# Which table row the empty places of an edge list gather, in a graph network kernel

**Trace summary.** The page is one execution under the profiler, slowest core; times in us unless marked ns, Lnnn a source line. Parts: engine busy times, 40 slices in busy tenths (PEclk is TensorE's granted clock), DMA queues, the critical chain, the costliest instruction groups (busy, mean ns, idle before and its releaser), DMA issues. The chain is left out here.

```text
span 2986.4 us, 44995 instructions
## 1 busy us (share of the span) xinstructions
PE 2271.7 (76%) x9602; PEld 1434.9 (48%) x9602; DVE 2208.6 (74%) x6988; ACT 1357.8 (45%) x3294; POOL 1814.8 (61%) x1841
## 2 busy tenths in 40 slices
PE   7999666776779978878783668888883688888970
PEld 3555344443444533333331456666661566666640
DVE  8999588777667668888887447777767377777777
ACT  2777610000014355555553366665551656566521
POOL 1777377777750057777772077777762377777732
PEclk6999778878769999999997768877776777787785
DMA  2333233333353433333332244444450444444431
GB/s 79 88 88 88 83 101 105 104 105 105 104 102 119 152 112 103 103 103 104 102 103 37 79 136 137 138 136 130 136 103 9 128 138 136 130 137 138 130 52 45
DMA packets 157445, 315.98 MB, mean 106 GB/s; under 512 B 34441, under 2 KB 97394, under 8 KB 157298
## 3 DMA queue, kind: packets, MB, share of 16 engines
q0 software_dynamic: 84992, 221.88, 29.1%
q1 hardware_dynamic: 70538, 90.60, 9.0%
q10 hardware_dynamic: 1768, 1.83, 0.2%
HBM read 257.77 MB, written 56.23 MB: 105 GB/s over the span
## 5 line engine op out<-in xcount | busy, mean ns | idle before, releaser
L865 POOL DMA_INDIRECT a_rows<-feature_table,by_src_take x832 | 802.0, 964 | 478.0 <-issue 232.4
L1466 POOL DMA_INDIRECT g_p_rows<-node_table,by_dst_take x832 | 789.1, 948 | 432.6 <-issue 244.6
L921 PE MATMUL a_bank<-a_rows,a_hots 128*128 128x256 f32 x1664 | 593.3, 460 | 196.0 <-DMA a_rows<-feature_table,by_src_take 107.1
L1672 PE MATMUL g_p_bank<-g_p_rows,g_p_hots 128*128 128x272 f32 x1664 | 634.0, 526 | 52.5 <-DVE g_p_rows L1504 30.8
L1495 DVE TENSOR_TENSOR acc<-acc,g_p_bank 128x272 f32 x832 | 358.6, 431 | 212.9 <-PE g_p_bank L1672 144.5
L921 PEld LDWEIGHTS a_bank<-a_rows,a_hots 128*128 128x128 f32 x1664 | 300.3, 215 | 446.2 <-issue 222.8
L1672 PEld LDWEIGHTS g_p_bank<-g_p_rows,g_p_hots 128*128 128x128 f32 x1664 | 380.2, 248 | 195.8 <-DVE acc L1495 81.9
L639 DVE TENSOR_TENSOR acc<-acc,a_bank 128x256 f32 x832 | 347.8, 418 | 101.7 <-PE a_bank L921 78.6
L616 DVE TENSOR_SCALAR a_hots<-col,by_src_local,weight 128x128 f32<-128x128 f32 x848 | 295.5, 350 | 96.0 <-issue 54.1
L1064 PE MATMUL f_py<-w_sb,f_ht 128*128 128x512 f32 (+1 forms) x800 | 323.2, 547 | 6.8 <-ACT f_ht L1032 6.8
L1504 DVE TENSOR_TENSOR g_p_rows<-g_p_rows,g_p_p_weights 128x512 f32<-128x512 f32 x416 | 281.4, 677 | 0.1
(11 more groups left out here) (381 smaller groups left out, 3441.8 us busy)
## 6 DMA issues: line engine op xcount, KB each, us to landing
feature_table<-f_y SPq DMA_DIRECT2D x50, 896.0 KB, 4.2
g_p_lists<-local_rows SPq DMA_DIRECT2D x52, 512.0 KB, 4.1
a_rows<-feature_table,by_src_take POOLq DMA_INDIRECT x832, 2.8
g_p_rows<-node_table,by_dst_take POOLq DMA_INDIRECT x832
node_table<-g_h SPq DMA_DIRECT2D x10, 660.0 KB, 3.4
w_sb<-in_L_gnn_conv_w SPq DMA_DIRECT2D x4, 896.0 KB, 8.8
sorted_codes<-code_i,dest POOLq DMA_INDIRECT x160
out<-x_sb SPq DMA_DIRECT2D x4, 640.0 KB
```

The costliest lines, as they stand in the source:

```text
L865: pool.indirect_dma_start(rows[:, c % RING, :], None, table, bass.IndirectOffsetOnAxis(ap=E.take[:, c:c + 1], axis=0)).then_inc(arrived[c ...
L921: pe.matmul(banks[u % len(banks)][:, 0:CH], hot[:, u % PAIR, :], rows[:, u, :], start=True, stop=True).then_inc(done, 1)
L1466: pool.indirect_dma_start(rows[:, c % SLOTS, 0:HROW], None, node_table, bass.IndirectOffsetOnAxis(ap=E.take[:, c:c + 1], axis=0)).then_inc ...
L1672: pe.matmul(banks[c % BANKS][:, 0:ACCW], hot[:, c % SLOTS, :], rows[:, c % SLOTS, :], start=True, stop=True).then_inc(summed, 1)
```

**Timings so far.**

- median of 3 runs: 2983.69 us (2982.64 to 2987.44)
- profiled execution: 2988.16 us, span 2986.4 us
- TensorE busy (matmul): 2271.7 us (76%)
- VectorE busy: 2208.6 us (74%)
- GpSimd busy: 1814.8 us (61%)
- ScalarE busy: 1357.8 us (45%)
- mean granted TensorE clock: 0.826
- gathers of the convolutions (L865): 832, 802.0 us busy
- gathers of the attention layers (L1466): 832, 789.1 us busy

**Reference program.**

```python
def graph_conv(x, row, col, etype, W):          # twice
    idx = row * 7 + etype
    s = segment_sum(x[col], idx)
    cnt = segment_sum(ones, idx)
    return (s / maximum(cnt, 1.0)[:, None]).reshape(N, 7 * C) @ W

def _gat_conv(x, src, dst, W, a_src, a_dst, b, heads, out_c):   # twice
    h = (x @ W).reshape(n, heads, out_c)
    s = einsum('nhc,hc->nh', h, a_src)
    d = einsum('nhc,hc->nh', h, a_dst)
    e = leaky_relu(s[src] + d[dst], 0.2)
    e = exp(e - segment_max(e, dst)[dst])
    alpha = e / (segment_sum(e, dst)[dst] + 1e-16)
    return segment_sum(h[src] * alpha[:, :, None], dst).reshape(n, heads * out_c) + b
```

**Modification.** The decode of both edge lists calls a new function. It makes a tile that holds the lane's number where the code is zero and 0 elsewhere, and takes the larger of it and the code less one. An empty place of lane p so gathers row p instead of row 0. In the attention pass, one exponential over a single partition takes as its scale a value from `goes_on` (1 where the first node of a group of columns goes on from the group before, else 0).

```diff
+def fill_up(v, S, step, E, taken):
+    nobody = E.hi[:, 0:CHUNKS]
+    step(v.tensor_scalar(nobody, taken, 0.0, S.row[:, 0:1], ALU.is_equal, ALU.mult))
+    v.scalar_tensor_tensor(E.take[:, :], taken, -1.0, nobody, ALU.add, ALU.max)
...
 def conv_decode(S, E):
...
         step(v.scalar_tensor_tensor(tf, S.etype[:, :], float(TROWS - TCODE), tf, ALU.mult, ALU.add))
-        v.tensor_scalar(E.take[:, :], tf, -1.0, 0.0, ALU.add, ALU.max)
+        fill_up(v, S, step, E, tf)
...
 def attention_decode(S, E):
...
         step(v.tensor_copy(tf, ti))
-        v.tensor_scalar(E.take[:, :], tf, -1.0, 0.0, ALU.add, ALU.max)
+        fill_up(v, S, step, E, tf)
...
                 def weigh(i):
                     act.wait_ge(lowered, 3 * i + 3)
-                    act.activation(old[:, :], old[:, :], ACT.Exp).then_inc(weighed, 1)
+                    act.activation(old[:, :], old[:, :], ACT.Exp, scale=M.goes_on[0:1, i:i + 1]).then_inc(weighed, 1)
```

**Predicted.** The prediction took GpSimd's gather issue as the bound, so only the four pass ends could shorten: 18 us, less about 1.3 us for added decode operations, net 16 to 17 us. It forecast 2968 us, range 2961 to 2978.

**Outcome.** Run time went down by 0.69%.

The changed kernel takes 2963.35 us (median of 6 runs, 2957.39 to 2965.3); the kernel before, run beside it, 2982.99 us (6 runs, 2981.32 to 2987.44). The ratio is 0.9931 (95% interval 0.992 to 0.9941), a gain of 19.6 us. The profiled executions have spans of 2986.4 us before and 2963.4 us after, 23.0 us apart. That is more than the medians differ, as the profiled execution before, 2988.16 us, lies above all six of its kernel's timed runs.

The account below looks back on a forecast made before the run.

Parts of the forecast that it names:

- GpSimd sets the pace, so only what follows the last issue counts: All four gather passes: GpSimd issues gathers one behind another, 946 ns each plus a gap; only time behind the last can shorten.
- The engines queue on the one row: Ends of passes: the 3,248 empty places all read row 0, so DMA engines seem to queue there; own lane rows remove it.
- The sign that the prediction read: Last 20 us of gathers: DMA share goes from 0.43 to 0.91 while the rate falls from 103 to 74 GB/s.
- The rival way: Slow tail stays, rereading 128 rows being as slow as one; only added operations show, 2985 us; no chance of its own given.
- The sum of the four ends: Time regained behind the last gathers of two convolutions and two attention layers, together 18 us.
- Second convolution, put at 3.5 us: Last addition at 1600.76 us would start at 1596.5 or a little later, so about 3.5 us come back.
- First attention layer, put at 5 us: End of the first attention layer's pass: 5 us gained, taken as an estimate beside the second layer's 5.6 us.
- First convolution, put at 4 us by likeness: End of the first convolution's pass: 4 us gained, taken beside the second convolution's about 3.5 us.
- Second attention layer, put at 5.6 us: VectorE idles 6.83 us for rows until 2879.73; with a landing at 2874.0 it would start 5.6 us earlier.
- The added operations: Two decodes: one more 128x416 operation each and a scaled form, at most 0.59 us each, about 1.3 us on the path.
- The scale read from a tile: Exponential of one row: the scale costs ScalarE little and lies under GpSimd's pace.
- The net of 16 to 17 us: Whole kernel: 18 us from the four pass ends, less about 1.3 us for the decodes' added operations.

**Why the prediction was right, and where a size was off.**

The main cause of the gain is that the 12 or 13 last gathers of each of the four passes, which belong to columns with no edge in them, all read one and the same 1 KB row (1,056 bytes in the attention layers), 128 times per gather. The DMA engines did that at 71 to 84 GB/s (stretches of 5 us in which they were busy 94% or more), while GpSimd asked for 128 rows each 1.25 us, 105 GB/s in the convolutions. They fell behind just where nothing followed to hide it. Lane rows in those columns alone gave 2963.64 us against 2984.87 us before; the whole change gave 2963.35 us against 2982.99 us; and lane rows in all empty places but those of these columns gave nothing, 2986.04 us against 2984.87 us.

**GpSimd sets the pace, so only what follows the last issue counts: right.** The four passes take 2094.4 us from first to last gather before and 2095.0 us after, while the time from the last gather to the last addition fell by 5.2, 5.4, 6.9 and 5.9 us. A partly filled column can be slow too: in the kernel before, the gather of column 181 of the convolutions, in which 108 of 128 places are empty, landed after 3.7 and 3.6 us and not 2.8 us. In the middle of a pass nothing comes of it.

**The engines queue on the one row: right.** With all empty places on row 1 the same instructions took 2985.29 us. So it is the sharing, and not row 0 or a part of the code. With the empty places spread over eight rows the time was 2966.42 us. The sign that the prediction read was weaker than it says: its stretch of 2860 to 2880 us reaches 9.7 us past the last gather (2870.3 us), so its low rate of 74 GB/s comes in part from gathers that weren't issued any more. Inside the issue the sign is there as well, the DMA engines 98% busy at 71 GB/s (the last two values of this stretch of the kernel before; the one ahead of them is the granted clock):

```profile
2865.00:2870.00 5.00, 4.17 (x27) 3.38 (x26) 2.88 (x10) 1.08 (x4) 3.81 (x4) 1.00 0.98 71
```

The rival way, in which the same 128 rows read again by each empty column are as slow as one, is refuted by the result itself: in the first convolution the DMA share over 860 to 870 us fell from 0.72 to 0.35.

A page bears on this. The Trainium skill, "DMA: Bandwidth & Descriptors", section "Latency and other measured facts", reports copies whose partitions lie 4 or 8 MiB apart in HBM at about half the rate of copies with a few KiB of padding, and infers, without claiming proof, that streams running in step fall on the same memory channel. No run here has such a pitch. The runs show another case, up to 128 lanes reading one row, and they don't show whether the cause is the same or which part of the memory path is the limit.

**The sum of the four ends was mis-sized: 18 us predicted, about 21 us measured.** In the two traces compared, the times from last gather to last addition fell by 23.3 us together. All the traces together give a steadier measure. In four of them the empty columns share one row, in three they have eight rows or 128 (the one with two rows is left out). From the last gather of a pass to the first of the next, or to the end of the kernel, the means of the two groups differ by 3.9 us (first convolution), 5.3 us (second), 6.2 us (first attention layer) and 5.8 us (second), 21 us together.
- Second convolution, put at 3.5 us: too small. The sum allowed 2 us for the matmul and the addition after the last landing, and a little more. The last addition now starts 3.69 us after the last gather, of which 2.7 us are the landing: 1.0 us is left. TensorE's granted clock was 1.00 (2.4 GHz) to the end of that stretch in both traces, so this is the rows' effect alone.
- First attention layer, put at 5 us: too small. From the last gather to the start of the last group of columns 8.04 us became 2.75 us, 5.3 us less (5.6 us between the means of the groups). In the two traces another 1.6 us came between that start and the last addition, but that lies within what executions differ by: this stretch took 31.96 us before and 30.38 us after, and in three other kernels whose empty columns share a row it took 29.93, 30.28 and 30.81 us. In the kernel before, TensorE's granted clock was lower over the first 16 us of it; that this makes the 1.6 us is not tested. The clock is the third value from the end of each line, 0.69 before and 0.82 after:

```profile
2237.00:2253.00 16.00, 11.65 (x32) 6.99 (x32) 11.83 (x36) 0.71 (x3) 0.00 (x0) 0.69 0.00 1
```

```profile
2222.00:2238.00 16.00, 10.47 (x37) 6.61 (x37) 12.91 (x39) 0.80 (x3) 0.00 (x0) 0.82 0.00 1
```

- First convolution, put at 4 us by likeness: right by what reaches the next pass, 3.9 us between the groups and 4.2 us between the two traces. The last addition itself came 5.2 us earlier. Before, the clock stood at 0.50 (1.2 GHz) from 860 us to that addition; after, it was 0.83 on average over 860 to 870 us. How much of the 5.2 us is the clock, and why a part of it is lost before the next pass, isn't shown.
- Second attention layer, put at 5.6 us, gave 5.8 to 5.9 us: a good number, in part by luck. The sum set the landing at 0.9 us for GpSimd plus 2.8 us, at 2874.0 us (which leaves 5.7 us of the wait, not 5.6), but the 2.8 us already count from the start of the gather: the first layer's last group, which waits for its rows, starts 2.75 us after the last gather. Counted rightly the wait gives 6.6 us. The kernel after gets only 5.8 us of it, as VectorE, busy until then, starts the group 3.64 us after the last gather.

**The added operations: right.** In place of one operation of 0.38 us the decode has two, 0.44 and 0.59 us (VectorE's timeline of the kernel after):

```profile
341.91 0.44 DVE L355 TENSOR_SCALAR s_hi<-s_lo,row 128x416 f32<-128x416 f32 x1
342.38 0.59 DVE L356 SCALAR_TENSOR_TENSOR by_src_take<-s_lo,s_hi 128x416 int32<-128x416 f32 x1
```

With the gap that is 0.7 us more for each decode, 1.4 us in all, where 1.3 us were taken. The scale read from a tile, put into the kernel before alone, left it at 2984.36 us against 2985.38 us.

The net of 16 to 17 us was therefore low by about 3 us against the measured 19.6 us, which is near the 21 us of the four ends less the added operations. The time of 2963.35 us lies within the range of 2961 to 2978 us.

**What to carry to other kernels.**

Padding entries of an index list should not all point at one row: give each lane a row of its own, or spread them over eight, which costs one more small vector operation per list, 0.7 us here. Look for a stretch where the DMA share rises and the rate falls at the same pace of issue, and ask whether anything behind it waits; the padding inside the lists cost nothing here, since at GpSimd's pace of issue gathers of distinct rows keep the DMA engines busy only 35 to 40% of the time, which leaves them room to catch up. Better still would be not to gather wholly empty columns at all, which was not tried here.

**What was unexpected of the hardware.**

- Two rows were nearly enough. One row was served at about 80 GB/s; with the empty places spread over two rows the last addition of the convolutions came 3.85 and 3.87 us after the last gather, like the 4.35 and 3.69 us with 128 rows. The kernel's median of 2970.39 us stays 7 us above, and the trace doesn't show why.
- The stretch ahead of the first gather, in which the change adds only the 0.7 us of the first decode, differs between executions by 5 us, and goes with TensorE's granted clock from 24 to 60 us. The first gather of the convolutions starts at 346.8 to 347.9 us in the four traces with a clock of 0.50 there, at 344.3 and 344.7 us in the two with 0.59, and at 342.6 and 342.9 us in the two with 0.63. A clock of 0.50 or 0.59 occurs with long ends of the passes and with short ones, so this isn't an effect of the change, and it explains 2.3 us of the 23.0 us between the two profiled executions. The stretch in the kernel before and in the kernel with lane rows in the empty columns:

```profile
24.00:60.00 36.00, 30.19 (x78) 10.22 (x77) 26.50 (x58) 5.00 (x9) 0.00 (x0) 0.50 0.01 2
```

```profile
24.00:60.00 36.00, 26.37 (x82) 9.28 (x82) 30.89 (x84) 9.87 (x16) 3.39 (x3) 0.63 0.01 2
```

TensorE needs 30.19 us of busy time for 78 matmul records at the lower clock and 26.37 us for 82 at the higher one.
